# First loads reordered over two queues, feature matrices packed into one chunk, and batch 0's key features ahead of its queries

**Trace summary.** The page is one execution under the profiler, slowest core; times in us unless marked ns, Lnnn a source line. Parts: engine busy times, 40 slices in busy tenths (PEclk is TensorE's granted clock), DMA queues, the critical chain, the costliest instruction groups (busy, mean ns, idle before and its releaser), DMA issues.

```text
span 282.5 us, 6056 instructions
## 1 busy us (share of the span) xinstructions
PE 265.7 (94%) x2094; PEld 255.2 (90%) x2094; DVE 212.0 (75%) x511; ACT 172.9 (61%) x341; POOL 95.4 (34%) x124
## 2 busy tenths in 40 slices
PE   8676899999979989899999999999999999999996
PEld 8565899999849889799999999999999999998895
DVE  2248797998738887989689595968969596854876
ACT  3467886889747545748385865938577584815500
POOL 1038648359055775700004031130503204051200
PEclk9879999999979999999999999999999999999999
DMA  6990079803022222260917438093562906010464
GB/s 213 353 311 2 2 216 300 311 1 100 1 77 74 96 75 71 85 196 2 307 63 227 170 115 291 3 300 112 188 204 76 335 0 193 3 33 0 126 216 149
DMA packets 27094, 39.53 MB, mean 140 GB/s; under 512 B 6671, under 2 KB 20518, under 8 KB 27072
## 3 DMA queue, kind: packets, MB, share of 16 engines
q1 hardware_dynamic: 24592, 34.84, 38.6%
q0 software_dynamic: 1920, 3.86, 4.0%
q10 hardware_dynamic: 560, 0.54, 0.6%
HBM read 29.58 MB, written 10.52 MB: 142 GB/s over the span
## 4 chain that ended last, share of the span: by engine, by line
PE 80%; DVE 9%; ACT 5%; DMA 2%; issue 2%; POOL 2%; ACTq 0%; DVEq 0%; POOLq 0%
PE bank L889 69%; PE bank L912 2%; DVE h_lo L1348 2%; PE bank L1246 2%; DMA raw<-in_attw 2%; PE bank L976 2%; PE bank L1232 2%; PE bank L991 1%; POOL sw_lo L500 1%; PE bank L1285 1%; DVE aw_lo L1348 1%; DVE h_hi L1550 1%; ACT v_hi L651 1%; DVE o L1482 1%; ACT aw_hi L614 1%
## 5 line engine op out<-in xcount | busy, mean ns | idle before, releaser
L583 POOL DMA_INDIRECT ybuf<-yw,to_row x24 | 27.2, 1133 | 73.8 <-ACT yw L832 69.0
L1348 DVE TENSOR_TENSOR ew_lo<-raw,ew_hi 128x1024 fp32r<-128x1024 f32 (+1 forms) x40 | 44.6, 1117 | 0.5
L1348 DVE TENSOR_TENSOR h_lo<-h_all,h_hi 128x320 fp32r<-128x320 f32 (+1 forms) x80 | 41.5, 518 | 2.8
L1550 DVE CAST h_hi<-h_all 128x320 fp32r<-128x320 f32 (+1 forms) x80 | 25.8, 323 | 22.5 <-ACT h_all L718 22.2
L889 PE MATMUL bank<-h_hi,ew_hi 128*128 128x320 f32 x128 | 40.7, 318 | 0.0
L889 PE MATMUL bank<-xe_hi,ew_hi 128*128 128x320 f32 x128 | 39.9, 312 | 0.0
L889 PE MATMUL bank<-xe_hi,ew_lo 128*128 128x320 f32 x128 | 39.6, 309 | 0.0
L889 PE MATMUL bank<-h_lo,ew_hi 128*128 128x320 f32 x128 | 39.6, 309 | 0.0
L889 PE MATMUL bank<-h_hi,ew_lo 128*128 128x320 f32 x128 | 39.6, 309 | 0.0
L889 PE MATMUL bank<-xe_lo,ew_hi 128*128 128x320 f32 x128 | 39.6, 309 | 0.0
L718 ACT ACTIVATE h_all<-bank,bexp 128x320 f32<-128x320 f32 x64 | 31.9, 530 | 9.3 <-PE bank L889 5.4
(11 more groups left out here) (227 smaller groups left out, 752.2 us busy)
## 6 DMA issues: line engine op xcount, KB each, us to landing
raw<-in_wch SPq DMA_DIRECT2D x36, 512.0 KB, 5.4
xbuf<-pre SPq DMA_DIRECT2D x1, 2580.0 KB, 13.2
ybuf<-pre SPq DMA_DIRECT2D x1, 2048.0 KB, 17.9
yk<-ybuf SPq DMA_DIRECT2D x4, 512.0 KB, 6.7
xg<-xbuf SPq DMA_DIRECT2D x8, 224.0 KB, 3.6
raw_ad<-in_adw SPq DMA_DIRECT2D x9, 160.0 KB
raw<-in_attw SPq DMA_DIRECT2D x5, 256.0 KB, 7.5
res<-in_x SPq DMA_DIRECT2D x4, 256.0 KB, 7.8
```

The lines of the kernel that those rows point to most:

```text
L583: g.indirect_dma_start(out=ybuf, out_offset=bass.IndirectOffsetOnAxis(ap=idx, axis=0), in_=yw[par][0:n, j, :], in_offset=None, bounds_chec ...
L1348: return v.tensor_tensor(dst, src, hi, ALU.subtract)
L1550: v.tensor_copy(h_hi[:, m, 0:n], src[:, 0:n]).then_inc(h_hi_done, 1)
```

**Starting point.**

| | us |
|---|---|
| median of 3 runs | 282.46 (281.78 to 282.52) |
| profiled execution, own time | 284.27 |
| its span in the profile | 282.5 |
| PE busy | 265.7 (94%) |
| DVE busy | 212.0 (75%) |
| ACT busy | 172.9 (61%) |
| POOL busy | 95.4 (34%) |

**Task.**

```python
x = x + xattn(layernorm(x), ctx, mask)           # then x = x + moe(layernorm(x))

def xattn(query, ctx, mask):
    q, k, v = heads(query @ Wq.T + bq), heads(ctx @ Wk.T + bk), heads(ctx @ Wv.T + bv)
    q_prime = relu(einsum('bhnd,fd->bhnf', q, Wqf))
    k_prime = relu(einsum('bhnd,fd->bhnf', k, Wkf)) * mask
    kv = einsum('bhnf,bhne->bhfe', k_prime, v)
    qkv = einsum('bhmf,bhfe->bhme', q_prime, kv)
    out = qkv / (einsum('bhmf,bhf->bhm', q_prime, k_prime.sum(2)) + 1e-8)
    return merge(out) @ Wo.T + bo
```

**Change tried.** The first loads are issued in another order: the context of batch 0 and the weights of keys, values, features and queries on SyncE's queue, the bias columns, the identity and batch 0's tokens on ScalarE's. The two feature matrices are stored without most of their zero blocks, side by side in one chunk (256 columns for the keys, 128 for the queries), loaded and split as one chunk of 384 columns; a matmul's rows of 64 or 32 partitions select the heads. The row of value biases is loaded alone, the two other rows later. ScalarE's square root table is loaded by a dummy operation ahead of its first work. Batch 0's key features are made ahead of its query projection, on TensorE, ScalarE and VectorE, and VectorE takes batch 0's statistics behind the splits of the weights of keys and values.

```diff
--- before.py
+++ after.py
@@ -63,6 +63,9 @@
 AD = KD * RANK + D
 AP3 = 3 * RANK
 NB = 10
+WK, WV, WF, WQ, WO = range(5)
+KFW = 4 * FD
+QFW = 2 * FD
 BQ, BK, MK = NB, NB + 2, NB + 4
 BCOLS = MK + NT
 
@@ -77,8 +80,9 @@
 
 def attention_groups():
 
-    order = [("k", 0, 0), ("v", 0, 0), ("tx", 0, 0), ("q", 0, 0)]
-    drained = [("tx", 0, 0), ("k", 0, 0), ("v", 0, 0), ("q", 0, 0)]
+    first = [("kf", 0, j) for j in range(4)]
+    order = [("k", 0, 0), ("v", 0, 0), ("tx", 0, 0)] + first + [("q", 0, 0)]
+    drained = order[:]
     for b in range(B):
         last = b == B - 1
         kf, qf, to, kv, tkv, qkv = ([(stage, c, j) for j in range(n)] for stage, c, n in (
@@ -87,7 +91,7 @@
         if b < 2:
             t2 = []
         if b < 1:
-            qkv, to, tb, wo = [], [], [], []
+            kf, qkv, to, tb, wo = [], [], [], [], []
         if last:
             order += kf + qkv + qf + kv + to + tkv + tb + t2 + [("lg", 0, 0)] + wo + [("tlg", 0, 0)]
             order += [("qkv", b, 0), ("qkv", b, 1), ("pos", 0, 0)]
...
@@ -322,7 +327,11 @@
         def raw_aw(i):
 
 
-            return raw[1 + i // 2][:, (i % 2) * (CH // 2):(i % 2 + 1) * (CH // 2)]
+            c = (i % 2) * (CH // 2)
+            return raw[1 + i // 2][:, c:c + (KFW + QFW if i == WF else CH // 2)]
+
+        def aw_part(t, i):
+            return t[i][:, 0:KFW + QFW] if i == WF else t[i][:, :]
 
         def xtok(b):
             return x[b].rearrange("(t p) d -> p t d", p=P)
@@ -370,16 +379,20 @@
             def load_context(b):
                 eng.dma_start(ctx_raw[:, :, S * b:S * b + S], ctx[:, :, S * b:S * b + S]).then_inc(ctx_in[b], 16)
 
-            eng.dma_start(res[:, 0:TT, :], xtok(0)).then_inc(x_in[0], 16)
-            eng.dma_start(cst[:, 0:P], cst_d[:, 0:P]).then_inc(ident_ld, 16)
-            for i in range(1, 3):
-                eng.dma_start(raw_aw(i), attw[i]).then_inc(aw_ld[i], 16)
-            eng.dma_start(brow[:, :, :], brow_d.partition_broadcast(P)).then_inc(brow_ld, 16)
-            for i in range(3, 6):
-                eng.dma_start(raw_aw(i), attw[i]).then_inc(aw_ld[i], 16)
+            def load_attention(i):
+                src = attw[i][:, 0:KFW + QFW] if i == WF else attw[i]
+                eng.dma_start(raw_aw(i), src).then_inc(aw_ld[i], 16)
+
+            load_context(0)
+            for i in (WK, WV, WF):
+                load_attention(i)
+            eng.dma_start(brow[:, 0, :], brow_d[0].partition_broadcast(P)).then_inc(brow_ld, 16)
+            load_attention(WQ)
             eng.dma_start(res[:, TT:2 * TT, :], xtok(1)).then_inc(x_in[1], 16)
             load_context(1)
+            load_attention(WO)
             eng.dma_start(cst[:, P:CCOLS], cst_d[:, P:CCOLS]).then_inc(cst_ld, 16)
+            eng.dma_start(brow[:, 1:3, :], brow_d[1:3].partition_broadcast(P)).then_inc(rows_ld, 16)
             for b in range(2, B):
                 eng.dma_start(res[:, TT * b:TT * b + TT, :], xtok(b)).then_inc(x_in[b], 16)
                 load_context(b)
...
@@ -505,7 +518,7 @@
             eng.wait_ge(const_ready, 1)
             mask_columns(0)
             values_low(0)
-            eng.wait_ge(brow_ld, 16)
+            eng.wait_ge(rows_ld, 16)
             g.tensor_scalar(brow[:, 2, :], brow[:, 2, :], 0.2, None, ALU.mult).then_inc(sb2_scaled, 1)
 
             eng.wait_ge(misc_ld, 32)
@@ -598,9 +611,9 @@
         def _(eng):
             a = nc.scalar
 
-            eng.dma_start(ctx_raw[:, :, 0:S], ctx[:, :, 0:S]).then_inc(ctx_in[0], 16)
-            eng.dma_start(raw_aw(0), attw[0]).then_inc(aw_ld[0], 16)
             eng.dma_start(bcol[:, :], bcol_d).then_inc(bcol_ld, 16)
+            eng.dma_start(cst[:, 0:P], cst_d[:, 0:P]).then_inc(ident_ld, 16)
+            eng.dma_start(res[:, 0:TT, :], xtok(0)).then_inc(x_in[0], 16)
 
             def full(stage, b, j=0):
                 eng.wait_ge(att_full, full_count(stage, b, j))
@@ -611,7 +624,7 @@
 
             def chunk_hi(i):
                 eng.wait_ge(aw_ld[i], 16)
-                a.activation(aw_hi[i][:, :], raw_aw(i), ACT.Copy).then_inc(aw_hi_done, 1)
+                a.activation(aw_part(aw_hi, i), raw_aw(i), ACT.Copy).then_inc(aw_hi_done, 1)
 
             def ln_sqrt(mvt, sdt, s_mv, s_sd, b):
                 eng.wait_ge(s_mv, TT * b + TT)
@@ -671,21 +684,26 @@
                     full("k", b - 1)
                 a.activation(ct_hi[:, :, :], ctx_raw[:, :, S * b:S * b + S], ACT.Copy).then_inc(ctx_high, 1)
 
+            queries = lambda j: qf_hi[:, j::4, :]
+            keys = lambda j: key_part(kf_hi, j)
+
+            eng.wait_ge(pool_const, 1)
+            a.activation(warm[:, :], ones[:, 0:1], ACT.Sqrt)
             context_hi(0)
-            chunk_hi(0)
-            ln1_sqrt(0)
-            ln1_apply(0)
-            chunk_hi(1)
-            turned_hi("tx", nt_hi, 0)
-            chunk_hi(2)
-            chunk_hi(3)
+            chunk_hi(WK)
+            chunk_hi(WV)
+            chunk_hi(WF)
             eng.wait_ge(bcol_ld, 16)
             a.activation(mask_hi[:, :], bcol[:, MK:MK + NT], ACT.Copy).then_inc(mask_hi_done, 1)
             biased_hi("k", k_hi, BK, 0)
+            ln1_sqrt(0)
+            ln1_apply(0)
+            chunk_hi(WQ)
+            turned_hi("tx", nt_hi, 0)
             values_hi(0)
+            features_hi("kf", keys, 0, range(4))
             biased_hi("q", q_hi, BQ, 0)
-            chunk_hi(4)
-            chunk_hi(5)
+            chunk_hi(WO)
             eng.wait_ge(misc_ld, 32)
             a.activation(gate_hi[:, :, :], gate_raw[:, :, :], ACT.Copy).then_inc(gate_hi_done, 1)
 
@@ -722,10 +740,10 @@
 
             shared_bias = bcol[:, 0:NB]
 
-            queries = lambda j: qf_hi[:, j::4, :]
             for b in range(B):
                 last = b == B - 1
-                features_hi("kf", lambda j: key_part(kf_hi, j), b, range(4))
+                if b:
+                    features_hi("kf", keys, b, range(4))
                 if not last:
                     context_hi(b + 1)
                 if b >= 2:
@@ -944,49 +962,47 @@
...
             def key_features(b):
                 done("k", b)
                 if b == 0:
-                    eng.wait_ge(aw_lo_done, 4)
+                    eng.wait_ge(aw_lo_done, WF + 1)
                 banks = [bank_of(("kf", b, j)) for j in range(4)]
                 for tt in range(TT):
                     tok = slice(tt * P, tt * P + P)
                     for k in range(KD):
                         for p in range(3):
                             for i in range(2):
-                                rows_i, cols_i = slice(FD * i, FD * i + FD), slice(S * i, S * i + S)
+                                rows_i = slice(FD * i, FD * i + FD)
                                 w, m = split3(k_hi[rows_i, k, tok], k_lo[rows_i, k, tok],
-                                              aw_hi[3][rows_i, cols_i], aw_lo[3][rows_i, cols_i])[p]
+                                              aw_hi[WF][rows_i, 0:KFW], aw_lo[WF][rows_i, 0:KFW])[p]
                                 ins = pe.matmul(banks[2 * tt + i][:, S * k:S * k + S], w, m, start=p == 0, stop=p == 2)
                                 if p == 2 and k:
                                     full(ins)
 
             def query_features(b):
                 done("q", b)
-                if b == 0:
-                    eng.wait_ge(aw_lo_done, 5)
                 banks = [bank_of(("qf", b, i)) for i in range(4)]
                 for k in range(KD):
                     for p in range(3):
                         for i in range(4):
-                            rows_i, cols_i = slice(GP * i, GP * i + GP), slice(P * i, P * i + P)
-                            w, m = split3(aw_hi[4][rows_i, cols_i], aw_lo[4][rows_i, cols_i],
+                            rows_i, cols_i = slice(GP * i, GP * i + GP), slice(KFW, KFW + QFW)
+                            w, m = split3(aw_hi[WF][rows_i, cols_i], aw_lo[WF][rows_i, cols_i],
                                           q_hi[rows_i, k, :], q_lo[rows_i, k, :])[p]
                             ins = pe.matmul(banks[i][:, S * k:S * k + S], w, m, start=p == 0, stop=p == 2)
                             if p == 2 and k:
...
@@ -1065,11 +1081,12 @@
                     pe.matmul(ps[7][0:FD, 0:FD], ones[:, :], ones[:, :], start=True, stop=True)
 
             eng.wait_ge(pool_const, 1)
-            spin(36)
+            spin(28)
             project_keys(0)
             project_values(0)
             eng.wait_ge(ident_ld, 16)
             turn_queries(0)
+            key_features(0)
             project_queries(0)
 
             def logits(n):
@@ -1109,8 +1126,8 @@
                 full(ins)
 
             for b in range(B - 1):
-                key_features(b)
                 if b:
+                    key_features(b)
                     attend(b - 1)
                 query_features(b)
                 key_values(b)
@@ -1392,25 +1409,7 @@
 
             def chunk_low(i):
                 eng.wait_ge(aw_hi_done, i + 1)
```

(82 more changed lines are left out.)

**Predicted.** The prediction took batch 0's chain of loads, splits and projections, ending on VectorE before batch 1's statistics, as the bound; 1.6, 1.3, 2.5 and 0.7 us sum to 6.1 us less, giving 276.4 us, between 274.0 and 279.5 (faster 0.92).

**Effect.** The edit saved 1.2% of the run time.

| | before | after |
|---|---|---|
| median (runs) | 282.49 us (4) | 279.78 us (4) |
| lowest to highest | 281.78 to 284.14 | 277.73 to 280.77 |
| profiled execution | 284.27 | 280.77 |
| its span | 282.5 | 278.9 |

The ratio is 0.9876 with a 95% interval of 0.9837 to 0.9914, about 3.5 us less (2.4 to 4.6). The two medians of four lie only 2.7 us apart, the two profiled executions 3.50 us. The median lies 0.28 us above the upper end of the forecast range; taken by the ratio from the 282.46 us that the forecast started from, the time is 279.0 us, inside it. A later series of the same kernel, four executions beside 13 of the kernel before (median 283.17 us), gave 0.9859 (0.9791 to 0.9928).

A forecast was written before the change was run, and what follows sets the result against it.

The forecast's parts named there:

- the change acts in batch 0's part: Ahead of 40 us TensorE waits (4.29 us busy in the 7 us from 9 to 16); the chain is loads, splits and projections.
- all later work moves with it: Everything behind batch 0's chain should move forward with it, if nothing later is tied to a fixed time.
- the key weights' earlier load: Start of batch 0: key weights waited for their load until 6.68; context and key weights first on one queue, 1.6 us less.
- the table load: ScalarE: the 1.28 us load in the middle of the split weights now runs ahead of the first load, 1.3 us less.
- the key features' low parts: VectorE, batch 0: they now run while TensorE makes the queries, ahead of the queries' split, 2.5 us less.
- the second feature chunk's split: Batch 0's splits: the second feature chunk's own pass falls away, 0.7 us less.
- the distance from these statistics to batch 1's transposes and key features stays: Batch 1: statistics at 25.10, transposes at 28.09 and key features at 34.45 should keep their distance.
- TensorE would idle once: Batch 0, before the queries' transposes: one new TensorE idle gap of about 2 us, set against the gain.
- counted nothing for the lower clock: Batch 0's key features on TensorE may run at the lower clock; ScalarE and VectorE set the pace, so no cost counted.
- the strongest way to no gain: Batch 0's tokens land late, VectorE stands at their statistics, idle TensorE drops its clock: 6.1 us eaten, 282.5 us.

**Why the kernel got 3.5 us faster, and not 6.1.**

The main cause of the gain: TensorE waits less in batch 0, 6.18 us for 9.00. Up to batch 1's key features, where both kernels have done the same work, the trace of the kernel before and that of the changed kernel show:

```profile
0.00:34.45 34.45, 25.45 (x233) 23.67 (x234) 17.61 (x41) 20.59 (x45) 13.66 (x29) 0.90 0.54 181
```

```profile
0.00:30.86 30.86, 24.68 (x216) 23.29 (x216) 16.94 (x40) 19.46 (x44) 13.55 (x29) 0.89 0.57 191
```

The columns are the stretch from the start to these key features, its length, and the busy time of TensorE first; near the end stands the granted clock. Idle time fell from 34.45 - 25.45 = 9.00 us to 30.86 - 24.68 = 6.18 us, 2.8 us less. The warming matmuls at the start, cut from 36 rounds to 28 as part of the change, took 0.7 us less (6.25 and 5.55 us). Together that is 3.5 of the 3.59 us by which this point moved, and the span is shorter by 3.6. The mean clock is the same (0.90 and 0.89), so it isn't the source of the gain in this pair. Over all executions with a clock of 0.986 to 0.988, the median span was 280.8 us before (22) and 277.8 after (4), 3.0 us less; the rest of the 3.5 us fits a mean clock that was more often higher (0.989 on average after, 0.985 before).

Taking the parts one at a time bears this out. They overlap, and their sum isn't the whole:
- With the key features put back behind the query projection, 2.1 to 2.6 us of the gain were lost by the times, 0.7 to 1.6 us by the spans at the same clock.
- With the loads put back in the old order and on the old queues, 1.2 to 1.6 us were lost (the intervals overlap; 1.1 to 1.4 us by the spans at the same clock).
- The early table load put alone into the kernel before gave a ratio of 0.9941 (0.9915 to 0.9967), and 1.1 us of span where both kernels ran at a clock of 0.987.
- The packing of the two feature matrices and the shorter warming were not tried alone, so what they are worth stays open.

The prediction, point by point:

1. It held that the change acts in batch 0's part and that all later work moves with it. Right: the key features of batch 1 moved by 3.59 us, the end of the span by 3.6.
2. It summed four terms (1.6 us for the key weights' earlier load, 1.3 for the table load, 2.5 for the key features' low parts, 0.7 for the second feature chunk's split) to 6.1 us by which batch 1's statistics come earlier on VectorE. The sum came out: they start at 19.16 instead of 25.10, 5.94 us. That is in part luck: with TensorE's gaps filled by dummy matmuls they start at 18.18, so the lower clock had taken about 1.0 us from this chain, for which the sum had nothing. The first term was too large. The key weights' split moved from 6.68 to 5.47, and the order of the loads isn't all of that: in four traces with the old order the split started at 5.55, 5.90, 6.68 and 6.72, in four with the new one at 5.47 to 5.63. What the new loads gave besides is the feature chunk: in the one trace of the changed kernel with the old loads, ScalarE waited 2.40 us for it.
3. It held that the distance from these statistics to batch 1's transposes and key features stays. This is the step that failed. The distance from statistics to transposes grew from 2.99 to 5.39 us, and 5.94 - 2.40 = 3.54 us of gain were left.

The reason is in the kernel before's own trace, in TensorE's lines for the query features, the key-value products and these transposes:

```profile
22.60 0.39 PE L991 MATMUL bank<-q_hi,aw_hi 32*128 32x256 f32 x4 [0.80 <-DVE aw_lo L1348]
...
24.73 0.30 PE L889 MATMUL bank<-kf_hi,v_hi 128*68 128x256 f32 x1 [1.16 <-DVE kf_lo L1384]
...
28.09 0.66 PE L912 MATMUL bank<-cst,xn 128*128 128x128 f32 x4 [0.35 <-POOL xn L479]
```

TensorE had waited only 0.35 us for the normalised tokens: its own key-value products had ended just ahead of them. So the chain through the statistics was longer than TensorE's by 0.35 us and no more. Shortened by 5.94 us, it left TensorE to decide. TensorE starts its queue of 24 query feature matmuls and 24 key-value matmuls when the last operand is ready: at 19.30 (the queries' low parts) instead of 22.60 (the low parts of the queries' feature chunk), which is 3.30 us. In the changed kernel it ran from there to the transposes without a pause, so the waits of 1.16 and 0.35 us are gone too; the lower clock of point 4 took back some 1.3 of these 4.8 us. GpSimd had the normalised tokens ready at about 22.15, 2.4 us before TensorE came to them:

```profile
21.07 1.08 POOL L492 TENSOR_SCALAR xn<-res,rstd,nmr 128x256 f32<-128x256 f32 x2 [0.21 <-PE bank L1007]
```

The changed kernel with the key features put back behind the query projection shows the same from the other side. There the statistics are late again (21.51), and the old distance of 2.99 us is back with the old wait:

```profile
24.50 0.66 PE L930 MATMUL bank<-cst,xn 128*128 128x128 f32 x4 [0.35 <-POOL xn L492]
```

4. It held that TensorE would idle once, for about 2 us ahead of the queries' transposes, and counted nothing for the lower clock behind that, since ScalarE and VectorE were to set the pace there. TensorE idled twice, 2.05 us there and 1.92 us ahead of the query features. Behind the first gap the lower clock cost the 1.0 us of point 2; behind the second, TensorE itself set the pace. In the changed kernel's first profile the query features and most of the key-value products ran at half clock (1.2 GHz for 2.4), behind the gap of 1.92 us; in a second profile of the same kernel, with the same gaps, they ran at full clock. From 16 to 24 us the granted clock was 0.79 and 1.00:

```profile
19.30 0.59 PE L1007 MATMUL bank<-q_hi,aw_hi 32*128 32x256 f32 x4 [1.92 <-DVE q_lo L1391]
19.68 0.42 PE L1007 MATMUL bank<-q_lo,aw_hi 32*128 32x256 f32 x4
```

```profile
19.57 0.29 PE L1007 MATMUL bank<-q_lo,aw_hi 32*128 32x256 f32 x4
...
23.15 0.60 PE L930 MATMUL bank<-cst,xn 128*128 128x128 f32 x4
```

The first fence is the first profile, the second the later one. The transposes start at 24.55 there and at 23.15 here, with the statistics at 19.16 and 19.21. Of the 2.40 us that the distance grew, the lower clock is thus 1.4 us and TensorE's own matmuls at full clock the other 1.0. With the two gaps filled by dummy matmuls the transposes came at 22.17, 4.0 us behind their statistics (3.9 in the second profile), and the median was 278.02 us (ratio 0.9832, 0.9791 to 0.9874).

5. It named as the strongest way to no gain that batch 0's tokens land late on the third place of their queue. They didn't: their statistics ran at 8.14, right behind the split of the value weights, with no wait for the load. The idle gap ahead of the queries' transposes had the forecast size, and the key features behind them ran at half clock: 2.86 us for 24 matmuls, where with the gaps filled they took 1.61.

**What to carry to other kernels.**

Before a gain on one engine's chain is passed on to the end, look at the wait with which the next engine receives it: the size of that wait (here 0.35 us) is all that it can give by itself, and beyond it the next engine's own queue, and what starts that, decides. Reordering by first use paid here where an in-order engine would stand before a late operand with ready work behind it, as ScalarE did for 2.40 us before the feature chunk. When the time moves by about 1%, compare executions at the same granted clock before splitting a gain into parts.

**What the runs showed of the hardware.**

The clock's drop is not the same in each execution. The changed kernel idled 2.05 and 1.92 us in one profile and 2.00 and 1.92 us in another; the stretch from 16 to 24 us ran at 0.79 in the first and at 1.00 in the second. With the old loads TensorE idled 3.06 us and the stretch around it, 9 to 16 us, still shows 1.00. Over the executions of the changed kernel the mean clock was 0.981, 0.988 or 0.994, with median spans of 278.9, 277.8 and 275.8 us: 1.1 and 2.0 us for a step. The Trainium skill ("TensorE: Matmul & The Clock Gate", the part on the HAM clock gate) calls the count of cold matmuls run-variable for one and the same kernel. These two profiles agree: the same matmuls behind the same 1.92 us gap ran at half clock in one and at full clock in the other.

Filling some gaps left the lower clock behind others. The kernel before ran at 0.76 from 9 to 16 us, at 0.79 from 16 to 24 and at 1.00 from 24 to 32; with its first two gaps filled it ran at 1.00, 0.98 and 0.80 in these stretches, and the time didn't change (ratio 1.0032, 0.9984 to 1.0079). With both gaps of the changed kernel filled, the profile shows 1.00 in all three.

The table load took 1.28 us, and after the early square root the copies, relus and scaled additions of batch 0 needed no other one. The Trainium skill ("ScalarE: Activation LUTs", "What ACT_TABLE_LOAD costs") has about 1283 ns for the load itself; the trace agrees. The drain of about 1380 ns that it adds to each switch does not show here: in the kernel before, ScalarE's work ahead of the load ended at 7.31, the load ran from 7.33 to 8.61, and the next work started at 8.62.
